# Order of the first loads and of the first chunks of an attention block

**Trace summary.** One profiled execution on the slowest core, in us unless ns is written; L12 is line 12 of the kernel. 1 busy time (PEld: TensorE's weight loads), 2 busy tenths in 40 slices (PEclk: granted clock), 3 DMA queues, 4 the chain that ended last, 5 costly groups with the idle time before them and its releaser, 6 DMA issues.

```text
span 267.6 us, 5933 instructions; the slowest of 8 cores (264.6 to 267.6 us)
## 1 busy us (share of the span) xinstructions
PE 234.8 (88%) x2240; PEld 162.7 (61%) x2240; DVE 199.4 (75%) x543; ACT 189.8 (71%) x298; POOL 167.1 (62%) x140
## 2 busy tenths in 40 slices
PE   1257879899889999999999999997999999999891
PEld 0246536687756767777776787785689554443230
DVE  0894998978889978878888787873358898968141
ACT  2039473586879789989899898978755676668940
POOL 0057458674079779987989879896766001102990
PEclk9999999999999999999999999998999999999997
DMA  6999999000000000520003300025002400000057
GB/s 115 250 279 270 266 218 153 6 0 2 0 0 2 2 0 5 88 34 0 2 2 61 59 2 0 4 34 87 2 2 46 74 0 0 2 1 1 2 198 272
DMA packets 13710, 17.03 MB, mean 64 GB/s; under 512 B 3473, under 2 KB 12818, under 8 KB 13682
## 3 DMA queue, kind: packets, MB, share of 16 engines
q1 hardware_dynamic: 11056, 13.05, 19.3%
q0 software_dynamic: 2112, 3.15, 7.3%
q10 hardware_dynamic: 514, 0.46, 1.1%
HBM read 10.36 MB, written 3.15 MB: 50 GB/s over the span
## 4 chain that ended last, share of the span: by engine, by line
PE 71%; issue 7%; ACT 7%; DVE 6%; POOL 4%; DMA 2%; ACTq 0%; DVEq 0%; POOLq 0%
PE ps L727 9%; PE ps L620 9%; PE ps L567 7%; PE ps L655 6%; PE ps L653 6%; PE ps L657 5%; PE ps L650 5%; PE ps L604 5%; PE ps L761 4%; PE ps L752 4%; DMA ident<-in_ident 2%; PE ps L576 2%; PE ps L785 2%; PE ps L541 2%; ACT vq L922 2%
## 5 line engine op out<-in xcount | busy, mean ns | idle before, releaser
L1627 POOL TENSOR_TENSOR pool<-pool 128x1024 f16<-128x1024 f32 x46 | 99.8, 2193 | 19.1 <-ACT pool L997 18.8
L1286 DVE TENSOR_REDUCE mxp<-ps 128x1 f32<-128x512 f32 x96 | 64.4, 689 | 11.6 <-PE ps L567 9.9
L997 ACT ACTIVATE pool<-ps 128x1024 f32<-128x1024 f32 x56 | 56.9, 1031 | 1.8 <-PE ps L620 1.8
L993 ACT ACTIVATE pool<-ps 128x1024 f16<-128x1024 f32 x46 | 47.3, 1029 | 13.9 <-PE ps L620 13.9
L653 PE MATMUL ps<-vs,pool 128*128 128x97 f16 x368 | 53.2, 207 | 0.4 <-DVEq L1215 0.4
L655 PE MATMUL ps<-vs,pool 128*128 128x96 f16 x368 | 53.1, 208 | 0.0
L657 PE MATMUL ps<-vs,pool 128*128 128x97 f16 x368 | 53.1, 206 | 0.0
L1035 ACT ACTIVATE pool<-ps,gelu_scale 128x512 f32<-128x512 f32 x48 | 31.1, 690 | 13.1 <-PE ps L752 12.9
L655 PEld LDWEIGHTS ps<-vs,pool 128*128 128x128 f16 x368 | 35.9, 98 | 6.9 <-issue 0.2
L653 PEld LDWEIGHTS ps<-vs,pool 128*128 128x128 f16 x368 | 35.7, 97 | 6.0 <-issue 0.9
L567 PE MATMUL ps<-ks,qs 96*128 96x512 bf16 x96 | 36.5, 382 | 0.5 <-DVE mxp L1286 0.4
(11 more groups left out here) (181 smaller groups left out, 463.5 us busy)
## 6 DMA issues: line engine op xcount, KB each, us to landing
xtok<-in_xtok SPq DMA_DIRECT2D x7, 768.0 KB, 14.2
xtok<-shift_row POOLq DMA_DIRECT2D x4, 768.0 KB, 6.7
out<-xtok SPq DMA_DIRECT2D x4, 384.0 KB, 3.2
wide<-in_x SPq DMA_DIRECT2D x6, 192.0 KB, 14.0
xtok<-in_xtok SPq DMA_DIRECT2D x4, 192.0 KB, 6.2
out<-xtok SPq DMA_DIRECT2D x1, 768.0 KB, 3.8
out<-xtok SPq DMA_DIRECT2D x4, 192.0 KB, 3.0
wp_raw<-in_w_proj_t SPq DMA_DIRECT2D x1, 576.0 KB, 9.2
```

Of the source, the lines that this page charges most:

```text
L993: act.activation(p_hi[:, i % RING, :].rearrange("p (h n) -> p h n", h=KPU), scores, ACT.Exp, scale=SCALE).then_inc(high_act, 1)
L997: act.activation(p32[:, i % RING, :].rearrange("p (h n) -> p h n", h=KPU), scores, ACT.Exp, scale=SCALE).then_inc(exp_done, 1)
L1286: v.tensor_reduce(mxp[:, t, c:c + 1], ps[:, MAX_BANKS[n % 2], :], AX.X, ALU.max).then_inc(mx_free, 1)
L1627: g.tensor_tensor(p_lo[:, i % RING, :], p32[:, i % RING, :], p_hi[:, i % RING, :], ALU.subtract).then_inc(low_pool, 1)
```

**Timings so far.**

| what | value |
|---|---|
| median of 3 runs | 269.39 us (269.34 to 269.57) |
| the profiled execution's own time | 269.41 us |
| its span in the trace, slowest core | 267.6 us (cores 264.6 to 267.6) |
| busy, TensorE / VectorE / ScalarE / GpSimd | 234.8 / 199.4 / 189.8 / 167.1 us |

**Task.**

```python
def _ln_c(v, eps=1e-6):
    m = jnp.mean(v, axis=1, keepdims=True)
    s = jnp.var(v, axis=1, keepdims=True)
    return (v - m) / jnp.sqrt(s + eps)

# _L0_conv_ref(_ln_c(x), ...), x is 4 x 384 x 64 x 64:
x_attn, x_skip = x[:, :96], x[:, 96:]
xn = (x_attn - u) / jnp.sqrt(s + EPS) * ln_w + ln_b    # u, s: over the 96 channels
qkv = _bn(jnp.einsum('oc,bchw->bohw', w_qkv, xn))      # 16 + 16 + 96 channels
attn = softmax(jnp.einsum('bcn,bcm->bnm', q, k) * 16 ** -0.5)
out = jnp.einsum('bcn,bmn->bcm', v, attn)
y = _bn(jnp.einsum('oc,bchw->bohw', w_proj, relu(concat(out, x_skip))))
# x + y, and then t + ffn(_ln_t(t)) over the 384 channels of each position
```

**Patch.** The vectors `bn1` go to SyncE's queue ahead of the weights, the identity stays alone behind `ln_row` on ScalarE's queue and gets a semaphore of its own, which is waited for where the identity is first read. All channel loads go to SyncE's queue, each behind the tokens of its chunk, and tokens and channels have semaphores of their own. In the order of work, the statistics of chunk 3 come before the maxima of chunk 0, and the scaling of chunk 3 before the stacks of chunk 2. The high part of the values (`high_v`) is a call of its own, and the copies to `ks` and `qs` signal separately. The products of chunks 2 and 3 come earlier, the turn of chunk 4 comes behind the first row turn, and the values of tile 14 come ahead of the second.

```diff
-N_QKV_LOADS, N_SCALE_LOADS, N_LOADS = 3, 2, 12
-EARLY_CHANNELS = 2
+N_QKV_LOADS, N_SCALE_LOADS, N_LOADS = 2, 2, 12
@@ SyncE
+            with nc.allow_non_contiguous_dma(reason="small vectors, once"):
+                sp.dma_start(bn1[:, :], A["bn1"]).then_inc(qkv_loaded, 16)
             sp.dma_start(raw_qkv[:, :], A["w_qkv"]).then_inc(qkv_loaded, 16)
             for t in range(TPC):
                 sp.dma_start(xtok[:, 0, t, :], xtok_v[:, t, :]).then_inc(first_arrived[t], 16)
             for j in range(NCH):
-                if j >= EARLY_CHANNELS:
-                    sp.dma_start(xch[:, ds(j * CH, CH)], A["x"][:, ds(j * CH, CH)]).then_inc(x_arrived[j], 16)
                 if j >= 1:
-                    sp.dma_start(xtok[:, j, :, :], xtok_v[:, j * TPC:(j + 1) * TPC, :]).then_inc(x_arrived[j], 16)
+                    sp.dma_start(xtok[:, j, :, :], xtok_v[:, j * TPC:(j + 1) * TPC, :]).then_inc(tokens_arrived[j], 16)
+                sp.dma_start(xch[:, ds(j * CH, CH)], A["x"][:, ds(j * CH, CH)]).then_inc(channels_arrived[j], 16)
@@ TensorE, phase_a
                 qkv_products(1)
+                qkv_products(2)
                 turn_stacks(0)
-                qkv_products(2)
+                qkv_products(3)
                 first_maxima(0, 0, 2)
                 turn_stacks(1)
                 first_maxima(0, 2, 2)
-                qkv_products(3)
-                first_maxima(1, 0, 2)
+                first_maxima(1, 0, TPC)
                 turn_stacks(2)
-                first_maxima(1, 2, 2)
                 qkv_products(4)
                 first_maxima(2, 0, 2)
                 turn_stacks(3)
                 first_maxima(2, 2, 2)
-                first_maxima(3, 0, TPC)
+                first_maxima(3, 0, 2)
                 qkv_products(5)
-
+                first_maxima(3, 2, 2)
+                qkv_products(6)
+
+                max_rows(0)
                 turn_stacks(4)
-                qkv_products(6)
-                max_rows(0)
...
-                max_rows(1)
                 early_values(14)
+                max_rows(1)
@@ ScalarE
-            qkv_loads = [(bn1[:, :], A["bn1"]), (ident[:, :], A["ident"])]
             act.dma_start(ln_row[:, :], A["ln"].rearrange("(o n) -> o n", o=1)).then_inc(ln_loaded, 16)
-            for j in range(EARLY_CHANNELS):
-                act.dma_start(xch[:, ds(j * CH, CH)], A["x"][:, ds(j * CH, CH)]).then_inc(x_arrived[j], 16)
+            act.dma_start(ident[:, :], A["ident"]).then_inc(ident_loaded, 16)
...
-            for j in range(EARLY_CHUNKS):
-                stack_k(j)
-                stack_q(j)
-                if j + 1 == EARLY_CHUNKS:
-                    copy_stacks(j)
-                scale_qkv(j + 1)
-                if j + 1 < EARLY_CHUNKS:
-                    copy_stacks(j)
+            high_v(0)
+            stack_k(0)
+            stack_q(0)
+            scale_qkv(1)
+            high_v(1)
+            copy_stacks(0)
+            stack_k(1)
+            stack_q(1)
+            scale_qkv(2)
+            copy_stacks(1)
+            scale_qkv(3)
+            high_v(2)
+            stack_k(2)
+            stack_q(2)
+            copy_stacks(2)
+            stack_k(3)
+            stack_q(3)
+            high_v(3)
+            copy_stacks(3)
+            scale_qkv(4)
+            high_v(4)
@@ VectorE
+                v.wait_ge(ident_loaded, 16)
                 link(v.tensor_scalar(diag[:, :], ident[:, :], sc[:, 6:7], None, ALU.mult))
...
             stats(2)
+            stats(3)
             maxima(0)
-            stats(3)
             maxima(1)
@@ GpSimd
-            for j in range(EARLY_CHUNKS):
-                bias_qk(j)
-                split_qk(j)
-                rstd_a(j + 1)
-                low_v(j)
+            bias_qk(0)
+            split_qk(0)
+            rstd_a(1)
+            low_v(0)
+            bias_qk(1)
+            split_qk(1)
+            rstd_a(2)
+            rstd_a(3)
+            bias_qk(2)
+            split_qk(2)
+            low_v(1)
+            bias_qk(3)
+            split_qk(3)
+            low_v(2)
+            rstd_a(4)
+            low_v(3)
```

More of the change, by code:

```diff
@@ L366, in build @@
         ln_loaded = sem("ln_loaded")
+        ident_loaded = sem("ident_loaded")
         ln_spread = sem("ln_spread")
@@ L372, in build @@
         first_arrived = [sem(f"first_arrived{t}") for t in range(TPC)]
-        x_arrived = [sem(f"x_arrived{j}") for j in range(NCH)]
+        tokens_arrived = [sem(f"tokens_arrived{j}") for j in range(NCH)]
+        channels_arrived = [sem(f"channels_arrived{j}") for j in range(NCH)]
         a_stat = sem("a_stat")
@@ L385, in build @@
         stk_turned = sem("stk_turned")
+        ks_copied = sem("ks_copied")
         stk_copied = sem("stk_copied")
@@ L536, in qkv_products @@
             def qkv_products(j):
-                pe.wait_ge(x_arrived[j], 32 if j else 16)
+                pe.wait_ge(channels_arrived[j], 16)
                 if j >= 2:
@@ L551, in turn_stacks @@
                 if j >= 1:
-                    pe.wait_ge(stk_copied, j)
+                    pe.wait_ge(ks_copied, j)
+                    pe.wait_ge(stk_copied, min(j, NG))
                 bk = bank16(2, BF16)
@@ L572, in first_max_tile @@
                 n = c * TPC + t
-                pe.wait_ge(stk_copied, c + 1)
+                if c == 0:
+                    pe.wait_ge(stk_copied, 1)
+                pe.wait_ge(ks_copied, c + 1)
                 if n >= 2:
@@ L835, in phase_a @@
                 first_maxima(2, 2, 2)
-                first_maxima(3, 0, TPC)
+                first_maxima(3, 0, 2)
                 qkv_products(5)
-                turn_stacks(4)
+                first_maxima(3, 2, 2)
                 qkv_products(6)
                 max_rows(0)
+                turn_stacks(4)
                 early_scores(0)
@@ L871, in phase_a @@
                 early_values(13)
+                early_values(14)
                 max_rows(1)
-                early_values(14)
                 scores(0)
@@ L893, in _ @@
         def _(act):
-            qkv_loads = [(bn1[:, :], A["bn1"]), (ident[:, :], A["ident"])]
-            assert len(qkv_loads) + 1 == N_QKV_LOADS
             act.dma_start(ln_row[:, :], A["ln"].rearrange("(o n) -> o n", o=1)).then_inc(ln_loaded, 16)
-            with nc.allow_non_contiguous_dma(reason="small vectors, once"):
-                for dst, src in qkv_loads:
-                    act.dma_start(dst, src).then_inc(qkv_loaded, 16)
-            for j in range(EARLY_CHANNELS):
-                act.dma_start(xch[:, ds(j * CH, CH)], A["x"][:, ds(j * CH, CH)]).then_inc(x_arrived[j], 16)
+            act.dma_start(ident[:, :], A["ident"]).then_inc(ident_loaded, 16)
             act.sem_inc(g_ready, len(UP_BANKS))
@@ L924, in scale_qkv, with high_v @@
                 last.then_inc(qkv_scaled, 1)
+            def high_v(j):
+                s = value_slot(j)
                 act.wait_ge(qkv_scaled, j + 1)
@@ L975, in copy_stacks @@
                 src = bank16(2, BF16)
-                last = act.activation(ks[0:NROW, ds(j * CH, CH)], src[0:NROW, 0:CH], ACT.Copy)
+                act.activation(ks[0:NROW, ds(j * CH, CH)], src[0:NROW, 0:CH], ACT.Copy).then_inc(ks_copied, 1)
                 if j < NG:
-                    last = act.activation(qs[0:NSTK, ds(j * CH, CH)], src[0:NSTK, CH:2 * CH], ACT.Copy)
-                last.then_inc(stk_copied, 1)
+                    act.activation(qs[0:NSTK, ds(j * CH, CH)], src[0:NSTK, CH:2 * CH], ACT.Copy).then_inc(stk_copied, 1)
                 if j == 0:
@@ L1080, in _ @@
             scale_qkv(5)
+            high_v(5)
             early_exponentials(3)
@@ L1086, in _ @@
             scale_qkv(6)
+            high_v(6)
             early_exponentials(6)
             scale_qkv(7)
+            high_v(7)
             early_exponentials(7)
@@ L1248, in sums @@
                 if j >= 1:
-                    v.wait_ge(x_arrived[j], 32)
+                    v.wait_ge(tokens_arrived[j], 16)
                 if j >= 2:
```

**Forecast.** The prediction took the first 45 us to be bound by a chain of waits across engines, not by one engine's throughput. Gains of 3.0 + 2.8 + 0.3 = 6.1 us took 269.4 to 263.3 us, range 261.0 to 266.0.

**After the run.** Change in run time: -1.3%.

| kernel | median us | range of 4 runs | ratio to the kernel before (95% interval) |
|---|---|---|---|
| before, same chip | 269.48 | 269.34 to 269.63 | 1 |
| changed | 266.01 | 265.02 to 266.82 | 0.9868 (0.9837 to 0.9899) |

What follows compares the result with a forecast made beforehand.

Steps and rivals of the forecast that it cites:

- The early start: VectorE's weight preparation starts near 4 us, not after the identity lands at 6.9 us; chunk 0 comes about 3.0 us earlier.
- The idle time filled by the statistics of chunk 3: Before the maxima of chunk 0, chunk 3's statistics fill 3.2 us of VectorE's idle time; 2.8 us counted as gain.
- the third term: Near 73 us, the values of tile 14 ahead of the row turn fill part of a wait, about 0.3 us.
- The sum of the two: In the first 45 us, gains of 3.0 us from the start and 2.8 us from filled idle time add up.
- Waits of some tenths come back between TensorE and VectorE: Around the early maxima, small returning waits reduce the 3.2 us of filled idle time to a 2.8 us gain.
- Behind 43 us ... the lead should reach the end.: After 43 us the orders are otherwise alike and later loads early enough, so the lead should last to the end.
- The way to the other side: TensorE's lower clock through 14 early tiles costs 11.6 us, giving 274.9 us; chance of a slower kernel 0.04.

**Why the prediction was right in its direction and too large in its size.**

It forecast 263.3 us, 6.1 us less, with a range of 261.0 to 266.0 us. Measured were 266.0 us, at the upper edge, and 267.0 us, above it, when the changed kernel was run again on another chip. The main cause of the gain is that the maxima of the first four chunks, on which the first softmax waits, end 3.1 us earlier in the mean of the cores (43.0 to 39.9 us). Both parts of the change do that, the new order alone (266.7 us, 3.3 us gained) and the new loads alone (267.4 us, 2.4 us gained). Together they brought 3.5 us (2.6 us in the second measurement), not 5.7 us. The main cause of the shortfall is that with the early start the tokens and channels of chunks 1 to 3 have not landed when they are wanted: with half of these tokens left out, the same kernel took 264.2 us.

At the end of the maxima the shortfall can be taken apart. The prediction had 3.0 + 2.8 = 5.8 us of lead there, and the mean of the cores was 3.1 us. Leaving out half of the tokens of chunks 1 to 3 brings 1.4 us of the missing 2.7 us, moving one block of TensorE's work out of an exchange with VectorE brings another 0.8 us, and the last 0.5 us is the early start, which was that much smaller.

- **The early start, 3.0 us.** The weight preparation on VectorE was to wait for the weights and small vectors only, not for the identity. On the slowest cores it began at 4.49 instead of 7.02 us, and the statistics of chunk 0 began 2.6 us earlier in the mean. The mechanism was right and the term 0.5 us too large: the preparation then waited 2.5 us for the weights themselves.
- **The idle time filled by the statistics of chunk 3, 2.8 us, with the third term 0.3 us.** VectorE idled 3.2 us ahead of the maxima of chunk 0 and then made the statistics of chunk 3; these were to go first. By itself this came close. With the old loads and the new order the gain was 3.3 us against 3.1 us, though the maxima ended only 2.2 us earlier in the mean.
- **The sum of the two is the step that failed.** The prediction added them, and said that the early start "removes about 3.0 us, and chunk 0 comes earlier by that", with a check of the first tokens only ("the first tokens should be there by then"). It held that nothing in this stretch is limited by throughput, but the DMA engines are: their busy share is 1.0 there. The 3.2 us of idle time on VectorE were also the reserve that hid late loads. With the new order that reserve is used up, and the DMA is busy without a break, so an earlier start of VectorE turns into waiting: 1.3 to 2.6 us for the tokens of chunk 1 on five cores, 0.4 to 1.0 us for those of chunk 3 on the other three, and 5.6 us in four waits of TensorE for channels on the slowest core. With half of the tokens of chunks 1 to 3 left out (1.15 MB less ahead of the channels of chunk 3) the joined change gained 5.6 us, nearly the 5.7 us of the two parts. By how much the same cut would help the new order alone was not measured.
- **"Waits of some tenths come back between TensorE and VectorE."** Most were tenths (0.17 us), but one was 1.44 us. The change puts TensorE's products of chunk 5, 1.91 us, between the two pairs of score tiles of chunk 3 that VectorE is about to reduce. With that one call behind the maxima these end 0.8 to 0.9 us earlier in the mean. The kernel took 265.2 us instead of 266.0 us (the intervals overlap, and TensorE's clock has a part in it), and, with half of the tokens left out, 263.0 instead of 264.2 us.
- **"Behind 43 us ... the lead should reach the end."** Not all of it did at once. The lead was 3.7 us at the first early scores and 2.7 us at the first f32 exponential of the main loop. The way to the other side that the prediction named, TensorE's clock, took this: eight value matmuls take 1.86 us at the lower level and 1.03 us at the higher, and the higher level came no earlier (the cores' mean start of the first group of 1.03 us is 51.3 us before and 51.2 us after), although the work that profits from it started 3.7 us earlier. The stretch took 28.7 us before and 29.8 us after in the mean; as the values of tile 14 save 0.4 us in it, the clock cost about 1.4 us. The prediction had this way at 11.6 us, for 14 slow groups, and left it out of its sum. Behind the first exponential 0.6 us of lead came back, and that is luck: a short drop of the clock that costs a core 1.65 us fell on four cores before and on one after (3 x 1.65 / 8 = 0.6 us).
- **The tile-14 values ahead of the row turn, 0.3 us.** They were to fill part of a wait. From the early scores to the first f32 exponential the shortest time of a core was 27.9 us before, and 27.5 us with the new order where TensorE was fast from the first group on (with the products of chunk 5 moved): 0.4 us, as forecast.

The DMA's rate explains the arrivals. Windows of the kernel before, core 1, and of the changed kernel, core 3 (us, busy time of each engine, granted clock, DMA share, GB/s):

```profile
10.00:15.00 5.00, 3.38 (x14) 2.79 (x14) 4.46 (x25) 0.44 (x2) 0.32 (x1) 1.00 1.05 307
15.00:20.00 5.00, 2.02 (x8) 1.73 (x8) 4.61 (x25) 2.48 (x9) 3.40 (x7) 1.00 1.08 273
```

```profile
10.00:15.00 5.00, 2.04 (x8) 1.78 (x8) 2.88 (x18) 2.04 (x7) 1.48 (x3) 1.00 1.01 250
15.00:20.00 5.00, 3.08 (x12) 2.79 (x13) 4.48 (x25) 2.40 (x10) 3.28 (x6) 1.00 1.07 272
```

The share is at 1.0 or above in both. The cores differ from each other, so the two kernels are compared by the mean of the eight cores: from 10 to 15 us 266 GB/s before and 265 GB/s after, from 15 to 20 us 279 and 283 GB/s, and 4.3 MB moved by 20 us in both. No more bytes move per microsecond after the change than before. A chunk is 960 KB, which at 281 GB/s is 3.5 us, and the statistics of a chunk take VectorE 3.4 to 4.0 us where nothing is waited for: in this stretch DMA and VectorE have nearly the same pace, so that whoever starts VectorE 2.6 us earlier finds the DMA behind. The rule in the Trainium skill, page "DMA: Bandwidth & Descriptors", section "Issuing engines are not separate DMA queues", is that DMAs started from different engines run on the same 16 DMA engines and interleave; moving the early channel loads from ScalarE's queue to SyncE's could then change which load lands first, but not how soon all have landed. By that rule, the trace agrees: the bytes moved by 20 us are the same.

Which load lands first did change. Before, the channels of chunks 0 and 1 were issued on ScalarE's queue at 2.1 and 2.6 us and took 8.1 us to land in the median, and TensorE did not wait for them. After, those of chunk 1 lie behind its 768 KB of tokens, and its products wait 2.58 us for them on the slowest core. So TensorE starts the products of chunk 0 2.2 us earlier in the mean (10.50 instead of 12.75 us), and ends those of chunk 1 at 16.7 us in both kernels. No run had the early start with the channels on their old queue, so how much of the loss is this order of the loads, and how much their sheer amount, stays open.

**What to carry to other kernels.**

Two edits that each take away an idle wait of the same chain do not add up when the idle time of one is what hides the next limit of the other; before adding them, go through every later load with the new, earlier time at which it is wanted, not only through the first. A fixed order of calls on an engine is a queue: an independent 1.9 us group put between two steps of a tight exchange with another engine cost that engine 1.44 us here. And a lead that is won ahead of the point where TensorE's clock rises shrinks, if the rise does not come earlier with it (here by about 1.4 us).

**What the runs showed of the hardware.**

**The higher clock comes at a different time on every core.** In the kernel before, on cores 0, 4, 6 and 7 the early values were fast from the first group, and on the others the first group of 1.03 us came 5.8 to 8.1 us behind the first early scores. TensorE timeline before, core 0, beside which core 1 took 1.86 us for its first group:

```profile
48.84 1.03 PE L604 MATMUL ps<-vq,pool 128*128 128x97 f32 x8
49.92 1.03 PE L604 MATMUL ps<-vq,pool 128*128 128x97 f32 x8
```

From the first early scores to the first f32 exponential of the main loop the four fast cores took 27.9 us, and the others 29.0, 29.1, 30.0 and 30.2 us. The program was the same, and so was its course up to there within 0.9 us. The slow groups go with the lower level, 1.2 GHz, and the fast ones with 2.4 GHz: on core 3 the granted clock reads 0.50 from 45 to 50 us and 1.00 from 75 us on. On core 1 it reads 1.00 from 45 to 50 us although the groups took 1.86 us there, so in the first 50 us the durations tell more than the clock column. The Trainium skill, page "TensorE: Matmul & The Clock Gate", section "What's actually happening", says that "the default state is throttled, and activity releases the throttle". The traces agree as far as they go, for what TensorE did before changes it. In the changed kernel score tiles stand between its products of chunks 5 and 6, and no core was fast from the first group; with the one call moved, the two products run back to back in 3.5 to 3.6 us ahead of the row turn, four cores of eight were fast from the first group, and the mean start of the first group of 1.03 us is 46.2 instead of 51.2 us. The same edit with half of the tokens left out made it none and four of eight again, the new order alone and the changed kernel run again had none, and the old order had four of eight with the old loads and with the new. Why it is four cores and not eight is open.

**A short drop of the clock in the middle of the kernel.** On cores 0, 1, 3 and 4 of the kernel before, the granted clock is 0.96 in the stretch from 180 to 220 us, and 1.00 on the other four. Cores with the drop took 133.6 to 133.8 us from the first f32 exponential of the main loop to the first activation of the feed-forward block, and the others 132.15 us: 1.5 to 1.7 us more. Four of eight cores had it before, one in the changed kernel, three when that was run again, and six with the products of chunk 5 moved, which is where a part of that lead was lost (5 x 1.65 / 8 = 1.0 us in the mean). What sets it off was not tried; it is open.

**Arrival differs from core to core.** In the changed kernel the statistics of chunk 1 start between 12.6 and 14.6 us, by how late the tokens land, while in the kernel before they start between 14.9 and 15.5 us on all cores. The cores do not load at the same rate. From 5 to 10 us cores 1, 4 and 7 of the changed kernel moved 272 to 282 GB/s, and the other five 192 to 205 GB/s; those three are the ones that did not wait for the tokens of chunk 1. When it was run again, four cores had 274 to 277 GB/s, others than the first time but for one, and again those started chunk 1 first. The spread of the kernel's time was 1.8 us, and 0.25 us with half of the tokens, so arrival has a part in it. It is not the only one, or not by these tokens alone: with the old loads and the new order the time spread over 1.4 us too.
